# Split-operand projections, and one pair of code steps moved to GpSimd

## What was changed

The x and B tiles of groups 1 to 7 (`FINE` = 5 tiles a group) are no longer one float32 product of 512 columns, but three float32r products (high x high, high x low, low x high) for each half of 256 columns. ScalarE rounds the high part of the weights, GpSimd subtracts to get the low part; the split of the first 256 time steps is made once. The last of the seven pairs of code steps is added by GpSimd instead of by DMA, and GpSimd ends each piece; the constant that the end added is added on VectorE in the second pair's pass. The order of the steps in all queues is written anew, and some waits of the first loads are moved.

```diff
+FINE = 5
...
+        w_at = -(-nc.sbuf_base // 32) * 32
         self.w = sm("w", [P, UNITS, KD * P])
+        self.w_lo = Arena(nc, "m_", w_at)("w_lo", [P, FINE, KD * P], F32R)
+        over = Arena(nc, "m_", self.raw_at)
+        self.xf, self.w_hi = over("xf", [P, 2, KD, SEQ - OWN], F32R), over("w_hi", [P, FINE, KD * P], F32R)
+        assert over.at <= self.raw_at + 4 * AHEAD * 3 * DM
...
-BY_VECTOR = 4
+BY_VECTOR, BY_DMA = 4, 2
...
-        elif p < self.by_vector:
+        else:
             dve.wait_ge(self.added, self.adds(m - HALVES + 1))
-            dve.tensor_tensor(acc, acc, left, ALU.subtract if PAIRS[p][2] > 0 else ALU.add).then_inc(self.added, 1)
-
-    def add_by_dma(self, pool, m):
-        if self.pair(m) >= self.by_vector:
+            sign = ALU.subtract if PAIRS[p][2] > 0 else ALU.add
+            if p == 1:
+                dve.scalar_tensor_tensor(out=acc, in0=acc, scalar=self.base, in1=left, op0=ALU.add, op1=sign).then_inc(self.added, 1)
+            else:
+                dve.tensor_tensor(acc, acc, left, sign).then_inc(self.added, 1)
+
+    def add_by_pool(self, pool, m):
+        acc, left = self.half(self.acc, m), self.slot(self.left, m, self.ring)
+        if self.pair(m) >= self.from_pool:
             pool.wait_ge(self.left_ok, m + 1)
             self.summed(pool, m - HALVES)
-            pool.dma_start(self.half(self.acc, m), self.slot(self.left, m, self.ring), accum_op=ALU.add).then_inc(self.landed[m % HALVES], 16)
-
-    def end(self, dve, n, out):
+            pool.tensor_tensor(acc, acc, left, ALU.add).then_inc(self.pooled, 1)
+        elif self.pair(m) >= self.by_vector:
+            pool.wait_ge(self.left_ok, m + 1)
+            self.summed(pool, m - HALVES)
+            pool.dma_start(acc, left, accum_op=ALU.add).then_inc(self.landed[m % HALVES], 16)
+
+    def end(self, eng, n, out):
 
         for h in range(HALVES):
-            self.summed(dve, LEVELS * (n + 1) - HALVES + h)
-        dve.scalar_tensor_tensor(out=out, in0=self.blocks(self.acc, n), scalar=self.base,
-                                 in1=self.per_block(self.unit[:, n % self.bufs, :], n), op0=ALU.add, op1=ALU.mult).then_inc(self.done, 1)
+            self.summed(eng, LEVELS * (n + 1) - HALVES + h)
+        eng.tensor_tensor(out, self.blocks(self.acc, n), self.per_block(self.unit[:, n % self.bufs, :], n), ALU.mult).then_inc(self.done, 1)
...
+                if g == 0:
+                    sp.wait_ge(rows_st, 16 * (1 + 2 * OT))
...
             def load_first():
+                sp.wait_ge(in_done, conv_last)
                 stored_pieces(DOWN_PIECES + -(-AHEAD // 2))
                 for f in range(AHEAD):
...
             sp.wait_ge(step_a, 8)
             for a in range(OT):
                 for r in range(2):
                     sp.dma_start(exc_dram[a, r].rearrange("g (j t) -> (g j) t", t=P), rows[r:HEADS:2, 1, a]).then_inc(rows_st, 16)
-            sp.wait_ge(rows_st, 16 * (1 + 2 * OT))
-
-            load_conv(0, 0)
-            load_conv(0, 1)
-            load_conv(0, 2)
+            load_exc(0, 1)
             load_dab(0, 0)
+            load_dab(0, 1)
+            load_conv(1, 1)
+            load_dab(1, 0)
+            load_conv(1, 2)
...
+            def low_fine(g, q):
+                if g > 0:
+                    pool.wait_ge(fine_hi, fine_count(g, q))
+                    pool.tensor_tensor(kept.w_lo[:, fine_units(q)], w[:, fine_units(q)], kept.w_hi[:, fine_units(q)].bitcast(F32), ALU.subtract).then_inc(fine_lo, 1)
+
+            def low_first():
+                pool.wait_ge(fine_hi, 1)
+                pool.tensor_tensor(kept.xf[:, 1], xn[:, :, 0:SEQ - OWN], kept.xf[:, 0].bitcast(F32), ALU.subtract).then_inc(fine_lo, 1)
 
             def code_adds(begin, end):
                 for m in levels(begin, end):
-                    codes.add_by_dma(pool, m)
+                    codes.add_by_pool(pool, m)
                     n, j = m // LEVELS, m % LEVELS + 1
+                    if j == 2 and n > 0:
+                        codes.end(pool, n - 1, codes.blocks(codes.acc, n - 1))
                     if j == 10 and n + 1 < PIECES:
                         codes.normalise(pool, n + 1)
+                    if m + 1 == codes.total:
+                        codes.end(pool, n, codes.blocks(codes.acc, n))
...
-                    if j == 4 and n > 0:
-                        codes.end(dve, n - 1, codes.blocks(codes.acc, n - 1))
...
+            def high_fine(g, q):
+                if g > 0:
+                    act.wait_ge(kept.w_ld[q], 16 * (g + 1))
+                    act.activation(kept.w_hi[:, fine_units(q)], w[:, fine_units(q)], ACT.Copy).then_inc(fine_hi, 1)
...
             def convolved(g, j):
 
                 width = conv_width(j)
+                if g > 0 and j < FINE:
+                    pe.wait_ge(fine_lo, fine_count(g, j // 2))
+                    if g == 1:
+                        pe.wait_ge(xs_lo, 1)
+                    wait_bank(pe, "conv", g, j)
+                    parts = (kept.w_hi, kept.w_lo)
+                    for h, xh in enumerate((kept.xf, kept.xs)):
+                        last = split3(pe, bank("conv", g, j)[:, h * OWN:(h + 1) * OWN],
+                                      lambda a, k: parts[a][:, j, k * P:(k + 1) * P], lambda a, k: xh[:, a, k, :], KD)
+                    last.then_inc(in_done, 1)
+                    return
                 pe.wait_ge(kept.w_ld[j // 2], 16 * (g + 1))
                 wait_bank(pe, "conv", g, j)
                 projected(bank("conv", g, j)[:, 0:width], j, width).then_inc(in_done, 1)
```

A group in TensorE's queue, as an example of the new order:

```diff
                 gate_pair(i - 1, 1)
                 convolved(i + 1, 0)
+                squares(i - 1)
                 turn_x(i, 1)
-                squares(i - 1)
                 convolved(i + 1, 1)
-                turn_x(i, 2)
                 turn_b(i, 0)
-                convolved(i + 1, 2)
                 turn_b(i, 1)
                 to_state(i, 0)
+                turn_x(i, 2)
                 to_state(i, 1)
                 turn_b(i, 2)
+                convolved(i + 1, 2)
+                inter(i, 0)
                 project(i - 1, 0)
                 convolved(i + 1, 3)
-                inter(i, 0)
+                to_state(i, 2)
+                turn_x(i, 3)
                 turn_b(i, 3)
-                turn_x(i, 3)
-                to_state(i, 2)
                 intra(i, 0)
                 convolved(i + 1, 4)
-                intra(i, 1)
-                inter(i, 1)
                 project(i - 1, 1)
                 convolved(i + 1, 5)
+                inter(i, 1)
+                intra(i, 1)
                 gate_pair(i, 0)
                 turn_x(i + 1, 0)
```

More of the change, by code:

```diff
@@ L159, with __init__ @@
 class Codes:
-    def __init__(self, nc, stack, name, pieces, ring, by_vector, w=None, over=None):
+    def __init__(self, nc, stack, name, pieces, ring, by_vector, by_dma, w=None, over=None):
         def sb(n, s, d=F32):
@@ L175, in sem @@
             return stack.enter_context(nc.semaphore(f"{name}_{n}"))
-        self.pieces, self.ring, self.by_vector = pieces, ring, by_vector
+        self.pieces, self.ring, self.by_vector, self.from_pool = pieces, ring, by_vector, by_vector + by_dma
         self.counts = min(ring, COUNTS)
@@ L190, in __init__ @@
         self.seq, self.norm, self.done = (sem(n) for n in ("seq", "norm", "done"))
-        self.landed = [sem(f"landed{h}") for h in range(HALVES)]
+        self.landed = [sem(f"landed{h}") for h in range(HALVES if by_dma else 0)]
         self.counted, self.left_ok, self.added = (sem(n) for n in ("counted", "left_ok", "added"))
+        self.pooled = sem("pooled") if self.from_pool < len(PAIRS) else None
         code = np.array(NF4, np.float32)
@@ L237, in summed @@
             eng.wait_ge(self.added, self.adds(m + 1))
+        elif self.pair(m) >= self.from_pool:
+            eng.wait_ge(self.pooled, self.pool_adds(m) + 1)
         else:
@@ L499, in main_phase @@
         sq, sg = sb("sq", [P, XT * OWN]), sb("sg", [P, XT, OWN])
-        ve, rs, half, one = sb("ve", [P, OT]), sb("rs", [P, OT]), sb("half", [P, 1]), sb("one", [P, 1])
+        ve, rs, one = sb("ve", [P, OT]), sb("rs", [P, OT]), sb("one", [P, 1])
         dab_at = -(-nc.sbuf_base // 32) * 32
@@ L617, in main_phase @@
         stat, mv = over("stat", [P, OT, 6]), over("mv", [P, OT, 2])
-        t_ve, rstd, t_half = over("ve", [P, OT]), over("rstd", [P, OT]), over("half", [P, 1])
+        t_ve, rstd = over("ve", [P, OT]), over("rstd", [P, OT])
         sc = over("sc", [P, OT, QK, QK])
@@ L867, in normalise_late @@
                 late.normalise(pool, 0)
-            pool.memset(half[:], -0.5).then_inc(const_ok, 1)
+            codes.normalise(pool, 0)
+            code_adds(0, 1)
+            low_first()
             pool.memset(one[:], 1.0).then_inc(const_ok, 1)
-            codes.normalise(pool, 0)
-            pool.wait_ge(const_ok, 2)
-            code_adds(0, 5)
+            low_fine(1, 0)
             for i in range(GROUPS - 1):
```

(168 more changed lines are left out.)

293 lines of the change are left out of this document (151 added, 142 removed).

## The program it belongs to

```python
xn = _layernorm(x)
proj = einsum('bld,pd->blp', xn, in_proj_w)         # gate | x, B, C | dt
conv = conv_bias + sum_k pad[:, k:k + L] * conv_weight[:, k]
x, Bm, Cm = split(silu(conv))                       # 8 groups: 4 tiles of x, 1 of B, 1 of C each
...                                                 # recurrence, gated norm
out = einsum('bli,di->bld', yn, out_proj_w)

absmax = max(abs(block of 64)); idx = searchsorted(bounds, w / absmax)
dq = NF4_CODE[idx] * absmax                         # for w1, w2, w3
h = silu(x @ dq1.T) * (x @ dq2.T); g = silu(h @ dq3.T)
x = x + s * g
```

## The kernel as it stood

| | before |
|---|---|
| median of 3 runs | 551.67 us (551.39 to 554.79) |
| span of the profiled execution, slowest core (4) | 552.7 us |
| spans of the 8 cores | 527.4 to 552.7 us |
| TensorE (PE) busy | 478.9 us, 87% |
| VectorE (DVE) busy | 420.4 us, 76% |
| ScalarE (ACT) busy | 363.2 us, 66% |
| GpSimd (POOL) busy | 194.9 us, 35% |
| queue of the accumulating DMAs (q0), share of 16 engines | 23.1% |

### Profiler output for the unedited kernel

One profiled execution on the slowest core, in us unless ns is written; L12 is line 12 of the kernel. 1 busy time (PEld: TensorE's weight loads), 2 busy tenths in 40 slices (PEclk: granted clock), 3 DMA queues, 4 the chain that ended last, 5 costly groups with the idle time before them and its releaser, 6 DMA issues.

```text
span 552.7 us, 6871 instructions; the slowest of 8 cores (527.4 to 552.7 us)
## 1 busy us (share of the span) xinstructions
PE 478.9 (87%) x2192; PEld 316.5 (57%) x2192; DVE 420.4 (76%) x594; ACT 363.2 (66%) x513; POOL 194.9 (35%) x168
## 2 busy tenths in 40 slices
PE   4785678999899999999999999799986996985895
PEld 3442234744655564674574574358474795875884
DVE  3666669895998899889999986997867852646543
ACT  2464957784786788689579676779994843661211
POOL 2200043342505604511571452164544006965000
PEclk9977989899999999999999999899988998995999
DMA  6926586699699999997799999679985588800001
GB/s 168 331 73 112 197 176 136 128 202 234 140 203 278 198 244 279 186 278 235 139 236 188 268 197 285 179 147 218 365 184 135 156 245 297 282 0 1 1 1 38
DMA packets 38082, 101.70 MB, mean 184 GB/s; under 512 B 5904, under 2 KB 11664, under 8 KB 36640
## 3 DMA queue, kind: packets, MB, share of 16 engines
q1 hardware_dynamic: 28976, 61.92, 40.4%
q0 software_dynamic: 6912, 24.19, 23.1%
q10 hardware_dynamic: 2160, 15.17, 8.0%
HBM read 68.36 MB, written 8.72 MB: 139 GB/s over the span
## 4 chain that ended last, share of the span: by engine, by line
PE 36%; DVE 15%; DMA 15%; ACT 12%; issue 12%; SPq 7%; POOL 2%; ACTq 0%; DVEq 0%; POOLq 0%
PE m_p_in L1697 16%; DMA q_acc<-q_left 8%; ACT q_count L280 4%; PE m_p_ou L1697 4%; ACT q_left L287 4%; DVE m_cv L939 4%; DMA m_dn<-in_dn 2%; DMA m_dab<-dat 2%; PE m_p_bg L61 2%; PE m_p_turn L61 2%; DVE q_acc L300 2%; PE m_p_in L61 2%; DMA k_raw<-dq_down 2%; PE m_p_st L1883 2%; PE m_p_ou L1883 2%
## 5 line engine op out<-in xcount | busy, mean ns | idle before, releaser
L1697 PE MATMUL m_p_in<-m_xn,m_w 128*128 128x512 f32 (+2 forms) x640 | 225.6, 505 | 20.2 <-DVE m_cv L939 19.3
L1697 PEld LDWEIGHTS m_p_in<-m_xn,m_w 128*128 128x128 f32 x640 | 122.3, 197 | 101.9 <-issue 91.9
L287 ACT ACTIVATE q_left<-q_count 128x1024 f32<-128x1024 int8 (+2 forms) x112 | 111.4, 1019 | 22.7 <-DMA q_acc<-q_left 22.4
L939 DVE SCALAR_TENSOR_TENSOR m_cv<-m_p_in,m_cp,m_cv 128x511 f32<-128x511 f32 (+2 forms) x144 | 97.2, 696 | 25.9 <-ACT m_cv L1400 20.0
L280 ACT ACTIVATE q_count<-q_w 128x1024 int8<-128x1024 f32 (+2 forms) x112 | 111.0, 1015 | 1.6 <-DMA m_dn<-in_dn 1.6
L306 POOL DMA_DIRECT2D q_acc<-q_left x48 | 43.3, 917 | 134.9 <-DVE q_acc L300 73.0
L1400 ACT ACTIVATE m_cv<-m_p_in,m_cp 128x512 f32<-128x512 f32 (+1 forms) x48 | 35.3, 737 | 47.0 <-PE m_p_in L1697 47.0
L300 DVE TENSOR_TENSOR q_acc<-q_acc,q_left 128x1024 f32<-128x1024 f32 (+2 forms) x48 | 55.2, 1170 | 3.4 <-ACT q_left L287 3.4
L1697 PE MATMUL m_p_ou<-m_ow,m_y 128*128 128x512 f32 x112 | 51.6, 604 | 0.0
L1000 DVE TENSOR_TENSOR_SCAN m_dec<-m_dab,m_eye 128x1024 f32<-128x1024 f32 x16 | 39.2, 2450 | 7.2 <-DMA m_dab<-dat 7.2
L838 POOL TENSOR_TENSOR m_rs<-m_ve,m_half 128x2 f32<-128x2 f32 x8 | 10.3, 1294 | 75.3 <-DVE m_ve L1038 75.3
(11 more groups left out here) (221 smaller groups left out, 757.5 us busy)
## 6 DMA issues: line engine op xcount, KB each, us to landing
m_w<-in_w SPq DMA_DIRECT2D x40, 512.0 KB, 8.1
q_acc<-q_left POOLq DMA_DIRECT2D x30, 512.0 KB, 5.3
m_dab<-dat SPq DMA_DIRECT2D x16, 512.0 KB, 11.8
m_ow<-in_ow SPq DMA_DIRECT2D x14, 512.0 KB, 10.3
q_acc<-q_left POOLq DMA_DIRECT2D x12, 448.0 KB, 8.1
q_w<-in_w ACTq DMA_DIRECT2D x5, 1024.0 KB, 7.9
dq_rows<-q_acc ACTq DMA_DIRECT2D x5, 1024.0 KB, 4.8
k_raw<-dq_rows SPq DMA_DIRECT2D x20, 256.0 KB, 8.4
```

The source lines that it names most:

```text
L287: act.activation(self.slot(self.left, m, self.ring), self.slot(self.count, m, self.counts), ACT.Relu, bias=self.both[self.pair(m)], scale= ...
L939: dve.scalar_tensor_tensor(out=out, in0=bank("conv", g, j)[:, first + begin - d:first + width - d], scalar=kept.cp[:, g, j, TAPS - 1 - d:T ...
L1697: last = pe.matmul(out, stat(k), mov(k), start=(k == 0), stop=(k == KD - 1))
```

## On the chip

New time over old: 1.0125, so slower.

The changed kernel takes 560.51 us (median, 558.97 to 561.16) against 553.23 us for the kernel before, timed beside it: a ratio of 1.0125, with a 95% interval of 1.0084 to 1.0166. All ratios here are formed from undisturbed runs of both kernels on the same chip; on the chip of the two experiments with long placeholders only two runs of the kernel before were undisturbed, so their intervals are wide.

A forecast was written before the change was run, and what follows sets the result against it. The groups were taken to run close to TensorE, with VectorE and ScalarE right behind. From 551.7 us, 14 us over seven groups and 2 us at the start, tail nothing, gave 535.7, predicted as 536 us, range 523 to 551.

The forecast's parts named there:

- GpSimd ... had room for that: In the groups, GpSimd could take some 13 us a group on top of 16 to 20, reaching 31 per 45 us.
- the wrong term: VectorE in the groups: losing a piece's end (2.29 us, about once a group) brings it to 39.3 us per 45.
- GpSimd's own terms: Per group: low parts about 2.5 times 1.97 us, one pair of additions 2 x 1.97, the end 3.94.
- TensorE's saving: Projections in the groups: 0.56 us a tile, 2.8 us a group, 19.6 over seven; TensorE about 40.4 us per 45.
- its own terms: ScalarE in the groups: high parts, 2560 columns a group at 1.05 us per 1024, add some 2.6 us.
- The start: Before the groups: step-size rows no longer hold the group loads back, which may give 2 us.
- the tail: The kernel's end: no gain was expected there.
- the part that was to bring 14 us: Split projections in the groups: of 2.8 us saved a group, 2.0 counted as showing, 14 us over seven groups.
- The other side as it was put: In the groups, TensorE and ScalarE wait 3 us each for in-order GpSimd: 21 us, about 559 us; slower by over 1%: 0.07.

The follow-up runs named there:

- the two experiments with long placeholders: Changed kernel with GpSimd's new work as near-full-length powers touching almost no memory: all of it, 530.92 us, ratio 0.963; only the low parts, 557.85 us, ratio 1.012.

## Afterwards

### Why the prediction was wrong

The change was forecast at 536 us (523 to 551), a gain of 2.9%. It is 1.25% slower (ratio 1.0125, 1.0084 to 1.0166), 560.51 us.

**The main cause: GpSimd and VectorE take turns over SBUF.** The added work on GpSimd (subtracting the high parts from the weights to get the low parts, adding one pair of code steps, scaling each piece at its end) reads two operands from SBUF, and VectorE's scan, additions and gating do so too. The trace after shows each waiting for the other's whole instruction. VectorE's busy time went from 420.4 to 462.3 us although its pass at the end of each piece was taken away, and in the groups it was busy for up to 44.86 of 45 us. With GpSimd's new work replaced by powers of a few columns, which kept it busy for 307.1 us (323.1 in the changed kernel) with almost no memory traffic, VectorE fell to 424.0 us and the kernel took 530.92 us, a ratio of 0.963 (0.950 to 0.976) to the kernel before. The same kernel with the real work has 1.0125: the difference is 4.9 points, about 27 us of 551.67. Some of that, up to about 7 us by an estimate, can be the 5% by which GpSimd's queue was shorter. TensorE's granted clock in the groups was 0.95 and 0.96 in these two kernels, so it isn't the clock.

**Where the step failed: "GpSimd ... had room for that".** The prediction added some 13 us a group to a GpSimd that was busy for 16 to 20 of 45, found 31, and took it as free. The 31 came true (30.71 and 29.77 us); the room did not. In the kernel before, between 85 and 375 us, VectorE's instructions with two SBUF inputs sum to 113 of 290 us, about 17.5 of 45. Without the end pass that is 15.5, and with GpSimd's 31 the two need some 46.5 us of SBUF turns in 45 (an estimate, which counts all of GpSimd's work): more than there is. From this followed the wrong term: VectorE was to fall to 39.3 us of 45 by losing the end pass; it rose to as much as 44.86. GpSimd's own terms were too small as well: 1.97 us for 1024 columns was the mean of an instruction that seldom met VectorE; the low parts took 2.60 and the pair's additions 2.80 us.

**What held: TensorE's saving, and it wasn't enough.** One tile as 24 split products was costed at 3.04 us from another stage of the kernel. The trace after has the 24 of a tile from 258.67 to 261.79 us at full clock, 3.12 us, against the 3.60 of a float32 tile: 0.48 us saved and not 0.56. TensorE fell from 42.47 to 39.96 and from 43.90 to 38.14 us in 45; 40.4 was forecast. Over the whole span it fell by only 10.8 us, from 478.9 to 468.1, as it was busy for 9.8 us more outside the stretch from 85 to 375 us; 19.6 was counted. Nothing came of it in time: the seven groups between the silu of group 0 and that of group 7 take 322.87 us before and 322.79 us after, where 14 us less was forecast. With GpSimd's new work as powers they take 304.9 us, 18 us less. So the gain in the groups is there when GpSimd's new work stays off SBUF. ScalarE, put at 37.2 us of 45 where its own terms give 36.9, was busy for 35.00 and 31.79 and wasn't the limit.

**The start and the tail.** The start was to give 2 us; the first silu starts 1.7 us later than before (53.61 against 51.87 us). The tail was to give nothing; what lies behind the last silu takes 4.0 us longer. With the groups 14 us short of their gain, these make up the way from 16 us faster to 5.7 us slower on the slowest cores.

**The new order of the queues costs.** With the new order alone, both parts undone, the kernel is 1.1% slower than before (1.0069 to 1.0148). It lets GpSimd's squares start during VectorE's scan, and VectorE's first addition of a piece wait for them: 3.53 us for the square and 2.42 for the addition there, 1.97 and 1.40 before. That these collisions are the whole of the 1.1% isn't shown.

**The parts, one by one.** Against the order alone, on one chip, having GpSimd add the last pair and end the pieces gains (0.9972 against 1.0108), with less waiting of ScalarE for accumulating DMAs: 36.4 us between 85 and 375 us with three pairs by DMA and the split in, 9.1 in the changed kernel. The split loses (1.0220 against 1.0108 on that chip, 574.33 against 567.73 us). So the part that was to bring 14 us costs 6 to 7. This isn't at odds with the share of the turns. When only the low parts were replaced by powers, the seven groups still took 319.5 and 310.4 us on two cores whose granted clock was 0.96 and 0.97, against 298.9 and 298.4 with all of GpSimd's new work replaced: most of what the turns cost comes from the pair and the ends, and by the ratios above they still save more than that in waits.

**The other side as it was put** was that TensorE and ScalarE would wait for GpSimd's in-order queue. TensorE waited only 1.3 us for low parts between 85 and 375 us, but 14.4 us for GpSimd's sums of squares (7.1 with the long powers, none listed before). With powers that kept GpSimd busy for 273.5 us the kernel took 527.89 us, with longer ones, 307.1 us, it took 530.92: 3 us more, or 2.5 points by the ratios 0.938 and 0.963, on two chips. So that way exists, and how large it is stays open within these bounds.

Still open: the exact shares of the low parts, the pair and the ends in the 27 us, and why the tail is longer.

### What to carry to other kernels

Before giving elementwise work to an idle GpSimd, count how long VectorE reads two SBUF tensors in the same stretch, and add GpSimd's time: in these traces both times add up in one queue that the two engines share, and the profile shows the waiting as busy time. VectorE's work with an input from PSUM doesn't count: it kept its length here (738 and 742 ns). Compare the duration of one unchanged instruction at its minimum and its mean; a gap between them is the price already paid. A placeholder that keeps an engine about as long but touches almost no memory tells its traffic from its queue.

### What the runs showed of the hardware that wasn't expected

- VectorE's scan over 128x1024 takes from 2.28 to 4.04 us in one trace, GpSimd's square from 1.90 to 3.76: the long ones overlap two-operand work of the other engine.
- The scaling of a piece on GpSimd, whose second operand is one column broadcast over each block, took 4.06 us for 2048 columns, near the 3.94 us of the normalisation of the kernel before, while additions of two full tensors took 2.80 us for 1024, with their waits for VectorE, and at least 2.10 us for 896.
- A power on GpSimd costs by its columns: 1.22 us for 4, 1.55 to 1.71 for 6, 2.11 to 2.56 for 10, 3.50 for 18, on 128 partitions.
- The granted clock of two cores of a chip was 0.86 in the groups while two others of the same die had 0.96 and 0.97. The seven groups took 319.9 and 321.2 us on the first two and 319.5 and 310.4 on the others: with VectorE busy for 257 to 262 of 270 us on all four, the clock decided little.
